# Loading each context pair in one 2 MB transfer instead of two of 1 MB

## The diff under test

Each pair but the last is loaded by one transfer (16 KB in each of 128 partitions) that raises one semaphore. TensorE waits for it before the first half of the keys, and has no wait of its own before the second. The last pair, the slots and what frees them are as they were.

```diff
-        k_loaded = [[sem(f"k_loaded{s}_{n}") for n in range(PARTS)] for s in range(SLOTS)]
+        k_loaded = [[sem(f"k_loaded{s}")] for s in range(SLOTS)]
...
-                pieces, loaded = (PARTS, k_loaded[i % SLOTS]) if i < PAIRS - 1 else (PIECES, piece_loaded)
+                pieces, loaded = (1, k_loaded[i % SLOTS]) if i < PAIRS - 1 else (PIECES, piece_loaded)
                 n = EC // pieces
                 for piece in range(pieces):
                     sp.dma_start(K[:, i % SLOTS, piece * n:(piece + 1) * n, :, :], context_rows(i, piece * n, n)).then_inc(loaded[piece], 16)
...
                 if part == 0:
                     wait(pe, ct_copied, i - 1)
 
-                pe.wait_ge(k_loaded[i % SLOTS][part], 16 * (i // SLOTS + 1))
+                if part == 0:
+                    pe.wait_ge(k_loaded[i % SLOTS][0], 16 * (i // SLOTS + 1))
                 keys_chunks(i, part * n, (part + 1) * n)
```

## The computation

```python
def xattn(Q, K, Wq_d, W_qk, Wkv_d, Wv_u):      # Q: layernorm(x), (64, 32, 1024); K: ctx_4096, (64, 257, 1024)
    C_q = Q @ Wq_d                             # 1024 -> 128
    C_kv = K @ Wkv_d                           # 1024 -> 64
    CqWqk = (C_q @ W_qk).reshape(b, n, H, LKV)
    scores = jnp.einsum('bnhl,bkl->bhnk', CqWqk, C_kv) / jnp.sqrt(LKV)
    attn = jax.nn.softmax(scores, axis=-1)
    V_up = (C_kv @ Wv_u).reshape(b, nkv, H, HD)
    out = jnp.einsum('bhnk,bkhd->bnhd', attn, V_up)
    return out.reshape(b, n, H * HD)

x = x + xattn(layernorm(x), ctx_4096, ...)
x = x + attn(layernorm(x), ...)                # down to 128, two state-space layers, up to 1024
x = x + ffn(layernorm(x), ...)                 # 4 experts of rank 16, top 2
```

## Where the time went without the edit

| | |
|---|---|
| time, median of 3 | 292.04 us |
| time of the profiled execution | 288.25 us |
| its span, slowest core (8 cores: 280.8 to 286.4) | 286.4 us |
| PE (TensorE) busy | 251.9 us (88%) |
| matmuls of the key projection, L988 | 125.5 us busy, 14.0 us idle before them, 13.0 of it for DMA K<-ctx |
| DMA queue of the loads | 12832 packets, 75.32 MB, 79.2% of 16 engines' span |
| K<-ctx | 62 transfers of 1024 KB and 4 of 512 KB, 26.3 us from issue to landing |
| the chain that ended last | DMA 49%, PE 40% |

### Its profile

How to read it: one execution, slowest core, us unless ns; L and a number is a source line. 1 busy time by engine, 2 the same in 40 slices (tenths; PEclk the granted TensorE clock), 3 DMA queues, 4 the chain that set the end, 5 groups by cost and what they waited for, 6 DMA issues and landing times.

```text
span 286.4 us, 5302 instructions; the slowest of 8 cores (280.8 to 286.4 us)
## 1 busy us (share of the span) xinstructions
PE 251.9 (88%) x2117; PEld 169.2 (59%) x2117; DVE 106.5 (37%) x320; ACT 80.5 (28%) x215; POOL 29.2 (10%) x99
## 2 busy tenths in 40 slices
PE   0389999999898898898899979998899899898994
PEld 0368556555555555555566546665556699896751
DVE  0613112421243141133225331431323449778542
ACT  1104121221121211122121212222122067765352
POOL 7200000000000000000000013000000720000020
PEclk9999999999999999999999979999999799999798
DMA  7999999999999999999999999999999800000003
GB/s 137 322 340 334 303 354 333 347 343 338 343 327 339 346 342 343 333 343 322 352 338 346 340 323 312 340 355 332 335 336 282 214 21 2 0 3 0 0 2 146
DMA packets 12856, 75.66 MB, mean 264 GB/s; under 512 B 1696, under 2 KB 2080, under 8 KB 4896
## 3 DMA queue, kind: packets, MB, share of 16 engines
q1 hardware_dynamic: 12832, 75.32, 79.2%
HBM read 74.27 MB, written 1.05 MB: 263 GB/s over the span
## 4 chain that ended last, share of the span: by engine, by line
DMA 49%; PE 40%; DVE 5%; ACT 2%; POOL 2%; issue 2%; SPq 1%; DVEq 0%; ACTq 0%
DMA K<-ctx 46%; PE CT_PS L988 15%; DMA X<-x 3%; PE S_PS L1010 2%; PE S_PS L1195 2%; PE CT_PS L1092 2%; PE CTX_PS L1041 1%; PE GEN_PS L1195 1%; PE S_PS L1056 1%; DVE K L643 1%; PE C_PS L1015 1%; PE S_PS L1099 1%; PE S_PS L981 1%; POOL WSUM L381 1%; PE CT_PS L1063 1%
## 5 line engine op out<-in xcount | busy, mean ns | idle before, releaser
L988 PE MATMUL CT_PS<-K,WKV 128*64 128x256 f32 x1024 | 125.5, 387 | 14.0 <-DMA K<-ctx 13.0
L988 PEld LDWEIGHTS CT_PS<-K,WKV 128*64 128x64 f32 x1024 | 72.2, 138 | 49.2 <-ACT CT L807 11.0
L470 DVE TENSOR_REDUCE NEGMAX<-S_PS 128x1 f32<-128x257 f32 x32 | 13.5, 420 | 94.0 <-PE S_PS L1010 94.0
L814 ACT ACTIVATE PR<-S_PS,NEGMAX 128x257 f32<-128x257 f32 x32 | 15.3, 477 | 96.7 <-DVE NEGMAX L470 96.7
L807 ACT COPY CT<-CT_PS 128x256 f32<-128x256 f32 x32 | 11.9, 373 | 53.6 <-PE CT_PS L988 53.6
L397 POOL COPY PL<-PR 128x1 f32<-128x1 f32 x32 | 5.9, 184 | 181.6 <-DVE PR L480 181.6
L1010 PE MATMUL S_PS<-CT,QB 128*128 128x257 f32 x64 | 21.7, 421 | 0.1
L1010 PEld LDWEIGHTS S_PS<-CT,QB 128*128 128x128 f32 x64 | 9.6, 190 | 9.6 <-issue 9.2
L487 DVE TENSOR_TENSOR PD<-PT_PS,CONSTS 32x512 f32<-32x512 f32 x8 | 5.4, 679 | 26.0 <-PE PT_PS L1030 26.0
L1041 PE MATMUL CTX_PS<-PT,C 128*64 128x64 f32 x256 | 14.5, 234 | 0.0
L1023 PEld LDWEIGHTS PT_PS<-CONSTS,PR 128*128 128x128 f32 x64 | 6.5, 143 | 13.0 <-issue 9.2
(11 more groups left out here) (250 smaller groups left out, 287.5 us busy)
## 6 DMA issues: line engine op xcount, KB each, us to landing
K<-ctx SPq DMA_DIRECT2D x62, 1024.0 KB, 26.3
K<-ctx SPq DMA_DIRECT2D x4, 512.0 KB, 26.3
X<-x SPq DMA_DIRECT2D x2, 512.0 KB, 6.9
out<-XN SPq DMA_DIRECT2D x4, 256.0 KB, 2.3
WA<-wa SPq DMA_DIRECT2D x1, 784.0 KB, 26.8
TAPB<-taps SPq DMA_DIRECT2D x1, 616.0 KB, 17.8
WQ<-wq SPq DMA_DIRECT2D x1, 512.0 KB, 8.3
WQK<-wqk SPq DMA_DIRECT2D x1, 512.0 KB, 9.7
```

The costliest lines, as they stand in the source:

```text
L470: V.reduce_max(NEGMAX[:, i % 2:i % 2 + 1], S_PS[i % 2][:, 0:NKV], AX.X, negate=True).then_inc(max_made, 1)
L814: A.activation(PR[:, i % 2, :], S_PS[i % 2][:, 0:NKV], ACT.Exp, bias=NEGMAX[:, one], scale=1.0, accum_out=SUMS[:, one]).then_inc(exp_made, 1)
L988: last = mm(CT_PS[i % 2][c * LKV:(c + 1) * LKV, 0:KMAIN], WKV[:, e, :], K[:, i % SLOTS, e, c, :], start=e == 0, stop=e == EC - 1)
```

## On the chip

Change in run time: +1.3%.

The kernel after takes 290.53 us, the median of 12 runs (288.73 to 292.58), beside 290.98 us for the kernel before in as many runs (285.44 to 292.65). The ratio is 1.0133, with a 95% interval of 1.0103 to 1.0162: slower by 1.3%, some 3.8 us.

What follows compares the result with a forecast made beforehand. The loads, at 338 GB/s, were taken to set the pace up to the last context pair. A later end of 2.3 us (up to 3.1) less half a microsecond for longer packets was put at +2.2 us: 294.2 us, range 290.3 to 297.5.

Steps and rivals of the forecast that it cites:

- The loads set the pace, and their rate hardly moves with rows of 16 KB: From about 60 us to the last context pair: DMA busy throughout at 338 GB/s; longer rows give at most 1%, 2 us.
- TensorE needs 5.3 us for a pair that takes 6.2 us to load, and waits ahead of nearly every one: Context pairs: TensorE is quicker than the loads, waits before the first half, and reaches the second 3.0 us later.
- Slots given back later don't starve the loads: Load queue: slots come back some 3 us later, but over three pairs are still queued, so no loss.
- TensorE starts each pair half a transfer (3.1 us) later: Each pair: TensorE may begin only when all of it has landed, 3.1 us later; a constant lag in the middle.
- The lag is paid once, at the end: Pairs 30 and 31: pair 30 landed by 211.29, last pair done about 221.9 instead of 219.6; 2.3 us, up to 3.1.
- The sum: Whole kernel: later end of 2.3 us, up to 3.1, less half a microsecond for fewer, longer packets; +2.2 us.
- a landing that may be later than the bound: Pair 30: had landed by 211.29; where the landing was later, the loss is up to 3.1 us instead of 2.3.
- within 1%: Whole kernel's time: a change of at most 1% either way, chance 0.49.
- the side that had been given 0.38: Whole kernel's time: slower by over 1%, chance 0.38.
- The rival named beforehand: Loading: 16 KB rows save packet costs, rate up 2%, 3.8 us back over 190 us; 290.5 us; no chance of its own.

## Review

### Why the prediction was right, and where its sum was off

The main cause is the later start. With one transfer and one semaphore a pair, TensorE begins a pair only when all 2 MB have landed; before, it began with the first half. While loads set the pace this only shifts its work. At the end of the loads the shift becomes time: over eight cores TensorE begins pair 29 at 203.0 us instead of 200.5 and the scores of pair 31 at 219.8 instead of 218.2. When the kernel before was given the late wait alone, with its two transfers a pair unchanged, it took 292.38 us beside 289.99 us, a ratio of 1.0062 (1.0028 to 1.0095); the changed kernel on the same chip, which was another than that of the first comparison, had 1.0085 (1.0055 to 1.0115). A wait for half a transfer more took 295.13 us, 1.0184. And with the last six pairs loaded in halves again, the changed kernel was at 1.0037 (1.0003 to 1.0071).

- **The loads set the pace, and their rate hardly moves with rows of 16 KB: right.** From 14 to 190 us the eight cores took in 338.9 GB/s each after and 337.6 before. 0.4% of the 200 us to pair 29 is some 0.8 us given back; the forecast counted 0.5 us. A second execution of the kernel before had 336.9 GB/s. On the other chip the changed kernel had 332.9 GB/s and the kernel with the late wait, rows of 8 KB, 333.6, so even this small gain isn't certain. The Trainium skill, page "DMA: Bandwidth & Descriptors", section "Rules for kernel authors", gives 128 partitions and at least 1 MiB a DMA for the highest bandwidth; both kernels meet it, and by that rule nothing was to be gained from 2 MB. The traces agree.
- **TensorE needs 5.3 us for a pair that takes 6.2 us to load, and waits ahead of nearly every one: too simple.** 5.3 us is the time of a pair without its group's sums. In the kernel before TensorE waited 12 to 16 us in all for context data in the 24 pairs between 60 and 206 us, some 0.6 us a pair and not 0.9. For the last two pairs, where the sum uses it, it fits (5.2 and 5.4 us); it misleads on how many pairs it takes to make up a lag.
- **Slots given back later don't starve the loads: right.** The last pair's pieces took 22.5 us from issue to landing instead of 26.3, still over 20 us of queue.
- **TensorE starts each pair half a transfer (3.1 us) later: right in kind, smaller here.** It was 2.5 us at pair 29 (203.0 less 200.5), and 2.7 us in a second pair of traces, of the changed kernel with pair 30 alone in halves and of the kernel before once more (203.2 less 200.5). 3.1 less the 0.8 us of the faster loads is 2.3, near the first; that this is the whole of the difference is an estimate from the two rates.
- **The lag is paid once, at the end: right, but the place was wrong, and this is the step of the sum that failed.** The forecast took 211.3 us, when the second half of pair 30 had surely landed, as the moment of its landing, and let pair 30 start there. In the trace of the changed kernel the slowest core starts pair 30 at 210.42 with no wait (209.3 in the mean of eight), because on seven of eight cores the last wait is that for pair 29. From there it has always data at hand: pair 29 takes 6.1 us with its group's sums, pair 30 5.2 us, the last pair 5.4 us. So on the slowest core the scores of pair 31 start 1.3 us later than in the kernel before (221.01 against 219.68), where this term of the forecast had 2.3 us. With pair 30 alone in halves again the scores of pair 31 start at 219.8 us all the same, and the kernel took 289.26 us, a ratio of 1.0080 (1.0036 to 1.0124).
- **The sum.** Of 2.5 us of later start, 0.8 us is regained up to the scores of pair 31 (16.9 us where the kernel before needs 17.7, with 0.6 us of waits in it), which leaves 1.6 us in the traces; what follows takes 65.3 us in both. Forecast were 2.3 us less 0.5 and a margin, +2.2 us in all. Its own terms give 1.8; for the 0.4 us between it names no term but a landing that may be later than the bound, and none was seen. The slowest core's span grew by 1.8 us, from 286.4 to 288.2.
- **The time and the chances.** Forecast were 294.2 us, or +0.7%, with "within 1%" as likeliest. The timed ratios are 1.0133 and, on the other chip, 1.0085. The direction was right. The measured median of 290.53 us lies only 0.2 us above the lower end of the forecast range, and that is luck more than insight: the forecast started from 292.04 us, the median of three runs of the kernel before, which are all above 290 us, while the median of twelve is 290.98 us. The size of the first ratio, some 3.8 us, is more than the traces' 1.6 to 1.8 us account for, and lies on the side that had been given 0.38; the second, 2.5 us, is near the forecast.

The rival named beforehand, a cost for each packet that longer rows save, would have given back 3.8 us; a gain of 0.4% in the rate is a fifth of what it needed.

What stays open is the size in the first comparison: 1.3%, where the profiled executions of the two kernels, 288.25 and 290.10 us, differ by 0.6%. The record accounts for part of it. Where every core had a granted clock above 0.95, the changed kernel took 289.7 us (five runs), 3.2 us above the 286.5 us of the four quickest runs of the kernel before. And the metric counts the slowest core: in those five runs it stood 2.6 us above the mean of the eight, in ten such runs of the kernel before on a chip of the same speed 1.5 us, so that some 1 us comes on top of the later start. On the other chip it was 1.9 us against 1.5 us (two and eight runs). Why the cores lie further apart is not known. Open too are the small remainders: of the late wait alone under the changed kernel (1.0062 against 1.0085, with overlapping intervals), which leaves room for a small cost of the large transfer itself, and of the last six pairs in halves above the kernel before (1.0037, just clear of 1).

### What to carry to other kernels

When loads set the pace, count a coarser transfer by what the consumer does last: the lag is hidden through the stage and paid where the loads end, less what idle time ahead of the last pieces gives back. Merge transfers early in the stream if it saves anything, and keep the last several fine: here splitting the last one gave little or nothing, since the consumer was still busy, and splitting the last six gave back most. How many that takes is the lag over what the consumer gains on the loads a pair, averaged over light and heavy pairs: 3.1 over 0.6, about five (an estimate; only one and six were tried). The Trainium skill, page "Perfetto Trace Analysis", section "DMA Optimizations", says that splitting DMAs into smaller chunks may allow some to start sooner, and the whole task to complete sooner if the DMA engines are generally idle; here finer transfers brought the end forward with DMA engines that were busy throughout, through the last pairs alone.

### What the runs showed that was not expected

Two chips differed more than the change: the loads of the changed kernel ran at 338.9 GB/s a core on one and 332.9 on the other from 14 to 190 us, and TensorE began pair 29 at 203.0 and 206.6 us. Landing times are to be compared on one chip.

Issuing was also different. The transfers of the context in the kernel before took the queue 495 ns each in the median and one of them 5.2 us, in the kernel after 328 ns and at most 0.7 us, as the views of the tile K show (columns: ns, smallest, median and largest, then first and last start). The kernel before:

```profile
L308 SPq DMA_DIRECT2D K<-ctx x66: 327/495/5179, 4.9 to 190.6; - x66
```

The kernel after:

```profile
L308 SPq DMA_DIRECT2D K<-ctx x35: 327/328/680, 4.8 to 193.2; - x35
```

With the queue over 20 us deep in both, nothing of this reached the time; that it comes from the number of transfers outstanding was not tried.
